# First feed-forward: down weights stationary, 512 tokens moving, and transposes back to token rows

### What does this kernel compute?

```python
h = _layernorm(x) * (1 + cb) + sb
shared = (silu(h @ sh_gate_w.T) * (h @ sh_up_w.T)) @ sh_down_w.T
probs = softmax(h @ router_weight.T)
top_v, top_i = top_k(probs, 2)
combine = (one_hot(top_i, 8) * (top_v / top_v.sum())[..., None]).sum(axis=1)
for e in range(8):
    gate, up = split(h @ gate_up_proj[e].T)          # 176 each
    out += (silu(gate) * up @ down_proj[e].T) * combine[:, e:e + 1]
out += sigmoid(h @ shared_gate_w.T) * shared         # 704 inner rows
x = x + gb * out
# then the second block: layer norm, causal attention of 16 heads, a second feed-forward
```

### Which lines change?

The down product's operands change places: 128 rows by 128 outputs of the weights are stationary and 512 tokens of the hidden values move, so that a sum has the outputs on partitions; there are six matmuls per chunk in place of twelve. At the end of a half a new ACT job ("dy") copies both banks to a new SBUF buffer `sumT`, and a new TensorE job ("dt") transposes it, four 128x128 float32 blocks per batch, into a bank laid out as before, from which "res" reads. For the first half "dt" stands after "wb" of the first chunk of the second half. For the second half "dt", "res", "rezero" and "rs" stand after the first unit "T" of the second attention.

```diff
--- before.py
+++ after.py
@@ -336,6 +336,14 @@
             b, u = g // units, g % units
             if b < B:
                 job("T", L, b, u, banks=[u % 2 * 2, u % 2 * 2 + 1])
+                if L == 1 and g == 0:
+                    for b2 in (2, 3):
+                        job("dt", 0, b2, banks=[4 - b2 % 2])
+                    for b2 in (2, 3):
+                        job("res", b2, banks=[])
+                    job("rezero", banks=[])
+                    for b2 in (2, 3):
+                        job("rs", b2, banks=[])
                 beside(L, b, u, True)
             if g and u % 2 == 0:
                 b2, q2 = (g - 2) // units, (g - 2) % units // 2
@@ -520,6 +528,8 @@
                     job("wb", h, i)
                     if n == HC0:
                         for b in (0, 1):
+                            job("dt", 0, b, banks=[3 + b])
+                        for b in (0, 1):
                             job("res", b, banks=[])
                     if n == 0:
                         job("op", L, B - 1)
@@ -546,11 +556,7 @@
                     job("wT", L, 2)
                     job("wT", L, 3)
                 job("dn0", h, HC0 - 1, banks=[3, 4])
-            for b in (2, 3):
-                job("res", b, banks=[])
-            job("rezero", banks=[])
-            for b in (2, 3):
-                job("rs", b, banks=[])
+                job("dy", h, banks=[])
         else:
             dense_tiles()
             expert_blocks()
@@ -772,6 +778,7 @@
         qkr, at = carve(arena, at, (2, 2 * NH, HD))
         rot, at = carve(arena, at, (2 * NH, HD))
         rot2, at = carve(arena, at, (2, 2 * NH, HD))
+        sumT, _ = carve(arena, at, (DC, 2 * S))
         aT, at = carve(arena, at, (2, DC, S))
         rs, at = carve(arena, at, (S,))
 
@@ -1064,7 +1071,7 @@
             move_maxima(1, 0)
 
             after_pe(sp, "dn0", (1, HC0 - 1))
-            after(sp, "dn0", (1,))
+            after(sp, "dt", (0, B - 1))
             after(sp, "op", (0, B - 1))
             spread_gates(1)
             load("wbase1", wbase1)
@@ -1282,13 +1289,21 @@
                     pe.wait_ge(d0lo_ready, n + 1)
                     pe.wait_ge(h0lo_ready, n + 1)
 
-                    for t in range(2 * TB):
+                    for c in range(DC):
                         for a, (w, d) in enumerate(PARTS):
-                            last = mm(pt[:, banks[t // TB], t % TB * D:(t % TB + 1) * D],
-                                      h0s[0:rows0(i), n % 2, d, t * P:(t + 1) * P], wd0s[0:rows0(i), n % 2, w, :],
-                                      start=i == 0 and t % TB == 0 and a == 0,
-                                      stop=i == HC0 - 1 and t % TB == TB - 1 and a == len(PARTS) - 1,
+                            last = mm(pt[:, banks[c], :], wd0s[0:rows0(i), n % 2, w, c * P:(c + 1) * P],
+                                      h0s[0:rows0(i), n % 2, d, :],
+                                      start=i == 0 and a == 0,
+                                      stop=i == HC0 - 1 and a == len(PARTS) - 1,
                                       skip_group_check=True)
+                elif kind == "dt":
+                    _, b = key
+                    after(pe, "dn0", (b // 2,))
+                    for j in range(TB):
+                        for c in range(DC):
+                            last = nc.tensor.transpose(pb[:, j * D + c * P:j * D + (c + 1) * P],
+                                                       sumT[:, c, (b % 2 * TB + j) * P:(b % 2 * TB + j + 1) * P],
+                                                       small["identf"][:, :])
                 elif kind == "xd":
                     t, = key
                     b, j = t // TB, t % TB
@@ -1576,6 +1591,10 @@
                     nc.scalar.activation(xst[:, :, :, :].rearrange("p e g r -> p g e r"),
                                          pt[:, banks[0]:banks[0] + 2, :].rearrange("p g (e r) -> p g e r", e=E),
                                          ACT.Copy, scale=LORA).then_inc(done[kind], 1)
+                elif kind == "dy":
+                    h, = key
+                    after_pe(act, "dn0", (h, HC0 - 1))
+                    nc.scalar.activation(sumT[:, :, :], pt[:, 3:5, :], ACT.Copy).then_inc(done["dn0"], 1)
                 elif kind == "bg":
                     t = key[0]
                     after_pe(act, kind, key)
@@ -1662,7 +1681,7 @@
                                         gate[half][:, b, :].unsqueeze(1).broadcast_to((P, TB, D)), ALU.mult)
                 if last:
                     ins.then_inc(done[kind], 1)
-                    dve.wait_ge(done[kind], nth[kind, (b // 2,) if kind == "dn0" else (L, b)] + 1)
+                    dve.wait_ge(done[kind], nth[kind, (L, b)] + 1)
                 else:
                     link(ins)
                 xb = x[:, b * TB:(b + 1) * TB, :]
@@ -1872,8 +1891,8 @@
                     layer_stats(step_of(0, FFN, key[0]) + B)
                 elif kind == "res":
                     b, = key
-                    after_pe(dve, "dn0", (b // 2, HC0 - 1))
-                    residual("dn0", 0, FFN, b, 3 + b % 2, last=b % 2 == 1)
+                    after_pe(dve, "dt", (0, b))
+                    residual("dt", 0, FFN, b, 3 + b if b < 2 else 4 - b % 2)
                 elif kind == "hs1":
                     b, = key
                     dve.wait_ge(hthi1_ready, b + 1)
```

### What did one profiled run look like?

The page is one execution under the profiler, slowest core; times in us unless marked ns, Lnnn a source line. Parts: engine busy times, 40 slices in busy tenths (PEclk is TensorE's granted clock), DMA queues, the critical chain, the costliest instruction groups (busy, mean ns, idle before and its releaser), DMA issues. The chain is left out here.

```text
span 675.6 us, 13236 instructions
## 1 busy us (share of the span) xinstructions
PE 608.6 (90%) x4814; PEld 497.2 (74%) x4814; DVE 484.6 (72%) x948; ACT 350.1 (52%) x613; POOL 302.4 (45%) x366
## 2 busy tenths in 40 slices
PE   6759998899999989999699889798997999999994
PEld 5546776678888768778466667587785988989983
DVE  5976877785665676585686786647994888888882
ACT  3344564445545445634558664345663556656661
POOL 4821310144443455353426341010556677777744
PEclk9878999989999999999999999898997999999998
DMA  8437000000000000000700001097476676776740
GB/s 291 130 114 314 2 3 3 1 1 1 1 1 0 1 1 0 1 1 2 281 18 2 2 4 49 1 371 259 151 273 208 216 214 180 190 212 179 192 117 7
DMA packets 23373, 67.51 MB, mean 100 GB/s; under 512 B 5179, under 2 KB 10075, under 8 KB 22797
## 3 DMA queue, kind: packets, MB, share of 16 engines
q0 software_dynamic: 9952, 31.01, 15.8%
q1 hardware_dynamic: 13357, 35.65, 15.0%
HBM read 50.70 MB, written 16.66 MB: 100 GB/s over the span
## 5 line engine op out<-in xcount | busy, mean ns | idle before, releaser
L1270 PE MATMUL psum<-hT_split,wgu_split 128*128 128x512 f32 x408 | 103.6, 404 | 1.6 <-issue 1.3
L1270 PEld LDWEIGHTS psum<-hT_split,wgu_split 128*128 128x128 f32 x408 | 76.4, 192 | 18.6 <-issue 2.4
L2129 POOL TENSOR_TENSOR wgu_split<-expert_weights,wgu_split 128x512 fp32r<-128x512 f32 (+1 forms) x34 | 44.0, 1294 | 85.5 <-ACT wgu_split L1519 85.5
L1483 ACT ACTIVATE arena<-psum 128x768 f32<-128x768 f32 x64 | 51.5, 809 | 50.3 <-PE psum L1216 49.9
L1372 PE MATMUL psum<-down_wide_high,hidden_split 128*128 128x320 f32 x322 | 75.7, 320 | 0.2 <-DVE hidden_split L1995 0.2
L1401 ACT ACTIVATE arena<-psum 96x1024 bf16<-96x1024 bf16 (+4 forms) x80 | 61.3, 814 | 24.0 <-PE psum L1157 15.0
L1750 DVE TENSOR_REDUCE arena<-psum 128x2 f32<-128x512 f32 (+1 forms) x96 | 61.0, 683 | 16.1 <-PE psum L1185 16.0
L1287 PE MATMUL psum<-wd_split,hidden_split 128*128 128x256 f32 (+1 forms) x408 | 59.1, 295 | 1.5 <-DVE hidden_split L1869 1.5
L1235 PE MATMUL psum<-arena 128*32 128x256 f32 (+1 forms) x1024 | 50.0, 337 | 7.6 <-ACT arena L1483 5.7
L1287 PEld LDWEIGHTS psum<-wd_split,hidden_split 128*128 128x128 f32 (+1 forms) x408 | 52.9, 191 | 2.9 <-issue 1.5
L1372 PEld LDWEIGHTS psum<-down_wide_high,hidden_split 128*128 128x128 f32 x322 | 52.8, 189 | 0.5 <-issue 0.5
(11 more groups left out here) (217 smaller groups left out, 1499.4 us busy)
## 6 DMA issues: line engine op xcount, KB each, us to landing
expert_weights<-in_wgu SPq DMA_DIRECT2D x1, 4224.0 KB, 14.0
lora_rows_dram<-lora_rows_out SPq DMA_DIRECT2D x8, 512.0 KB, 5.4
lora_b<-in_wb SPq DMA_DIRECT2D x8, 448.0 KB, 4.7
gate_rows_dram<-base_rows_out SPq DMA_DIRECT2D x8, 448.0 KB, 5.0
up_rows_dram<-base_rows_out SPq DMA_DIRECT2D x7, 448.0 KB, 2.9
expert_weights<-in_wmod SPq DMA_DIRECT2D x6, 512.0 KB, 6.6
expert_weights<-in_wd SPq DMA_DIRECT2D x1, 2176.0 KB, 18.8
expert_weights<-in_wbase SPq DMA_DIRECT2D x1, 1792.0 KB, 9.0
```

What stands on the lines that cost most here:

```text
L1270: last = mm(pb, wgs[:, n % 2, w, c, int(kind == "u"), :], hTs[:, d, c, :], start=t == 0, stop=t == len(terms) - 1)
L1483: nc.scalar.activation(pr[n % 4], src, ACT.Exp, scale=SCALE).then_inc(done[kind], 1)
L2129: gp.tensor_tensor(wgs[:, n % 2, 1, :, :, 0:nr], wgu0[:, :, :, i * P:i * P + nr], wgs[:, n % 2, 0, :, :, 0:nr].bitcast(F32), ALU.subtract)\
```

### How fast was the old version?

| what | value |
|---|---|
| time, median of 3 runs | 677.64 us (677.41 to 680.07) |
| profiled execution, its own time | 677.39 us |
| span of the profile | 675.6 us |
| PE busy, whole span | 608.6 us (90%) |
| DVE / ACT / POOL busy, whole span | 484.6 / 350.1 / 302.4 us |
| down matmuls (L1287) | x408, from 149.1 to 321.1 us, 59.1 us busy |
| gate and up matmuls (L1270) | x408, 103.6 us busy |
| 150 to 235 us: PE / DVE / ACT busy | 82.73 / 53.31 / 41.17 of 85 us |
| 235 to 322 us: PE / DVE / ACT busy | 82.26 / 60.02 / 42.19 of 87 us |
| 322 to 420 us: PE / DVE / ACT busy | 87.92 / 69.92 / 60.45 of 98 us |
| granted TensorE clock, 150 to 322 us | 1.00 |

### Faster or slower?

About level: a run takes 0.46% more time than it did.

The changed kernel takes 682.03 us (median of 20 runs, 676.81 to 684.73); the kernel before, in 20 runs beside it, 678.38 us (676.08 to 682.13). The ratio is 1.0046, with a 95% interval of 1.003 to 1.0062: a slowdown of about half a per cent. The profiled execution took 679.0 us, less than the typical one.

A forecast was written before the change was run, and what follows sets the result against it. TensorE was taken to set the time where the change acts (busy 82.3 of 87 us). 8.3 - 1.0 - 0.9 - 1.7 = 4.7 us saved, with a little loss allowed, gave 673.2 us, range 670.0 to 676.3.

The forecast's parts named there:

- the seam: At the start of the second block's attention, query transposes wait for the copy and 0.9 us of transposes: about 1.7 us added.
- The saving per chunk: In the down product, six matmuls of 512 columns replace twelve of 256: 0.245 us less per chunk, 8.3 us over 34.
- Half of the weight loads do not hide: In the down product, weight loads at 256 columns do not hide; dropping half of them gives the 8.3 us.
- The loss of 0.5 us at the end of each half: The last down product waits for the last hidden chunk's split through DVE and ACT: 0.5 us per half, 1.0 in all.
- The transposes' own time: On TensorE, four float32 transposes take 0.43 us, so sixteen cost 1.7 us and eight of them 0.9 us.
- their price in the busy half: Eight transposes stand in the busy second half of the tokens and cost 0.9 us of TensorE there.
- The rival that the prediction named: Second block's attention: first unit disturbed by 5 us or more, gain gone, about 679 us; no chance of its own given.

### Why was the prediction wrong?

The forecast was 673.2 us, 4.7 faster by its sum; measured were 682.03 against 678.38, 3.65 slower and outside the range of 670.0 to 676.3. The main cause: the wide product (six matmuls of 512 columns in place of twelve of 256) saves about 1.5 us where 8.3 less 1.0 were counted on, and bringing the second half's sums back to tokens at the start of the second block's attention, the seam, costs more than that. The wide product alone ran in 676.87 us against 678.35 for the kernel before beside it (1.5 saved). With the second half's copy and transposes added it was 1.8 us slower than the kernel before (680.81 against 679.00), so these cost 3.3; with the first half's it was 0.1 faster (678.30 against 678.41), so these cost 1.4. With the seam's waits taken away, by copying on VectorE and transposing where TensorE idles anyway, the changed kernel fell from 682.97 to 679.45 us. On top of this, the kernels with the wide product ran at a lower mean clock, which the sum had no term for.

- **The saving per chunk was mis-sized, and this step failed first.** The prediction gave twelve narrow matmuls 1.62 us and six wide ones 1.37, which made 8.3 us over 34 chunks. The 1.62 us ran from the first down matmul's start, and that start stands 0.04 us behind the start of the selector product, whose 512 columns were still streaming: the first down matmul shows 0.47 us where the median is 0.28. Without this head the narrow group takes 1.43 us. The gate and up matmuls, by which the wide form was priced, gave 1.37 us, and the wide form measured without its head takes just that. Two down products in a row, with no head, agree: 3.13 us narrow, 3.04 us wide. The saving is 0.05 to 0.08 us per chunk in place of 0.245. From the first to the last down product, in a trace without half-clock stretches in between (the change with its copy on VectorE), it comes to 1.5 us, 1.15 in the first half of the tokens and 0.34 in the second, where TensorE's waits for other engines stayed as long (1.8, 1.1, 1.0 and 0.6 us, before 1.8, 1.0, 1.0 and 0.6).
- **"Half of the weight loads do not hide" was wrong.** 24 loads and 24 matmuls of 256 columns take 3.13 us, 130 ns each, and 12 of either with twice the columns take 3.04 us, 253 ns each: half of the loads gone saved 0.09 us, so they ran almost wholly beside the matmuls. The Trainium skill (TensorE: Matmul & The Clock Gate, "Step-by-step: what each phase is for") says the same in general: the engine pulls a weight load ahead of running matmuls, so that the next weights load while this matmul runs. The trace agrees, with these 0.09 us.
- **The loss of 0.5 us at the end of each half** hardly showed: the wait before the last down product went from 0.96 to 1.02 us and from 0.58 to 0.64. That is as small as the saving per chunk that was to cause it.
- **The transposes' own time was right, their price in the busy half was not shown.** Eight took 0.9 us, as predicted from 0.43 us for four. In the trace the first half's fell into an idle stretch that shrank from 1.31 to 0.48 us and cost nothing. In the runs they cost 1.4 us, with overlapping intervals.
- **The seam was rightly sized in the trace and too low in the runs.** Predicted were 1.7 us; the two traces of the changed kernel have 1.62 and 1.63. The runs put 3.3 us on it, part of it at a lower clock. What was not foreseen is the load of ACT's exponential table, 1.28 us, pushed behind the copy; with the copy on VectorE it was back in idle time, and this gave 1.2 us at most (680.84), so it is a small part. The rival that the prediction named, a first unit of attention disturbed by 5 us or more, is not what the traces show: they add 1.6 us there.
- **The granted clock was missing from the sum.** In 83 runs the kernel before has a mean clock of 0.9655, the changed one 0.9618 in 20 runs and 0.9607 in 12. All six kernels with the wide product and no spare matmuls stand between 0.9607 and 0.9637; the kernel before, and the one with the copies and transposes on the narrow product (0.9663), stand above. One straight line through the runs of all kernels, each with its own offset, falls by about 460 us per unit of mean clock, so a difference of 0.0037 is worth some 1.7 us; that is an estimate. At equal clock the line still leaves the changed kernel about 1.2 us slower, and the wide product alone 2.5 us faster. For hiding the seam it gives 1.6 us, as much as the traces have there. In the traces the loss has a place: after a short wait of TensorE the clock stands at 0.50, and twelve gate and up matmuls take 4.6 us in place of 3.0. The six wide-product kernels without spare matmuls left seven traces, and six of these have such a stretch in the feed-forward (two at 273 us, the rest between 218 and 244); the two narrow ones left one trace each and have none. At the start of attention both traces of the changed kernel and that of the second half's transposes alone have two, the others one or none, one of them twice as long. The Trainium skill (TensorE: Matmul & The Clock Gate, "What's actually happening") has the half clock as the default state, which activity releases; with TensorE kept busy by spare matmuls in its waits the mean clock of the changed kernel rose to 0.9687, so the runs agree.

Three things stay open. Spare matmuls gained the kernel before nearly as much (678.4 to 676.3) as the changed one (682.0 to 678.1; 3.0 and 3.1 us in means of the runs), so the clock does not explain the whole difference. The parts do not add up across the two forms: the copies and transposes on the narrow product cost nothing (678.46 against 678.35), though their trace has the same 1.67 us at the seam, while on the wide product they cost 5.1. The narrow one regains 1.3 us at a buffer wait at 486 us, but both traces of the changed kernel lack that wait too. And why the wide form meets the half clock more often was not found: the waits ahead of these stretches are nearly the same in the narrow one.

### What carries over to other kernels?

Price a job from two equal jobs in a row, or look at its first matmul by itself: from its first start to the next job's start it can take in the tail of what streams ahead, here 0.19 of 1.62 us. Exchanging operands to halve the weight loads is worth little where 256 columns already cover a load, as here (3.13 against 3.04 us for two chunks), and a layout change that must be undone at a seam needs a place where TensorE waits anyway. This kernel, whose TensorE is 90% busy, is also sensitive to its clock (some 460 us per unit, an estimate from all runs): compare the mean granted clock of many runs and not one trace.

### What was not expected of the hardware?

- Waits of about 1 us in a busy stretch (0.95, 1.02 and 1.85 us) were followed by the half clock in some traces and not in others, and this comes and goes between runs of the same program: the changed kernel had it at 273 us in one trace and at 221 us in the other.
- Half the clock cost 1.6 us each time in the feed-forward, where TensorE is the bound (4.60 to 4.62 us for twelve matmuls, 3.0 at full clock).
- Matmuls that compute nothing made the kernel before faster, from 678.41 to 676.25 us, with a ratio of 0.9947 (0.9927 to 0.9967).
- Weight loads of 128 columns hid almost fully behind matmuls of 256 columns: 3.13 us for 24 pairs, 130 ns each, against 3.04 us for 12 pairs of 512 columns.
